# A transformer block with modulated norms: the first loads split, gates and FFN modulation moved behind the first group's projections

## What was changed

- The first loads are split. Half of batch 0 of x (group 0) comes first, then the first 512 of the 1536 columns of wmod (the attention's shift and scale), then Wq, Wk and Wv, then the other half of x, then the other 1024 columns of wmod. The x of batch 1 is issued ahead of W1.
- On TensorE the modulation products are cut in two: the attention's before the first transposes, the FFN's and the gates' behind projection 3 of group 0.
- On DVE the first half of the modulation comes right behind the first normalisation. The statistics of group 1 and `theta_in_turns` move behind `qkv_bias`, and the second half of the modulation stands with `gates`, between the second and the third `add_qk_row` of group 0.
- wmod lies in other parts of the ring of q, so some waits are added where a buffer is written again.

```diff
-        wm = q_ring[:, :, :, :].rearrange("p a t d -> p (a t d)")[:, 0:DC * 6 * D] \
-            .rearrange("p (k n) -> p k n", k=DC)
+        wm_a = q_ring[:, 0, TPG:ROWS, :].rearrange("p t d -> p (t d)").rearrange("p (k n) -> p k n", k=DC)
+        wm_b = q_ring[:, 1, :, :].rearrange("p t d -> p (t d)").rearrange("p (k n) -> p k n", k=DC)
         xn_rows = xn_b[0:BATCH, :, :].rearrange("p t d -> p (t d)")
...
             sp.dma_start(c8, c).then_inc(ld_c, 16)
-            sp.dma_start(wm, wmod.rearrange("(k p) n -> p k n", p=P)).then_inc(ld_wm, 16)
-            sp.dma_start(xr[:, 0, :, :], x_v[0]).then_inc(x_in, 16)
+            wmod_v = wmod.rearrange("(k p) n -> p k n", p=P)
+            sp.dma_start(xr[:, 0, 0:TPG, :], x_v[0, :, 0:TPG, :]).then_inc(x_half, 16)
+            sp.dma_start(wm_a, wmod_v[:, :, 0:2 * D]).then_inc(ld_wm, 16)
             for i, w in enumerate((Wq, Wk, Wv)):
...
                              w.rearrange("(k p) n -> p k n", p=P)).then_inc(ld_qkv, 16)
+            sp.dma_start(xr[:, 0, TPG:ROWS, :], x_v[0, :, TPG:ROWS, :]).then_inc(x_in, 16)
+            sp.dma_start(wm_b, wmod_v[:, :, 2 * D:6 * D]).then_inc(ld_wb, 16)
             sp.dma_start(wo_sb[:, :, :], Wo.rearrange("(k p) n -> p k n", p=P)).then_inc(ld_wo, 16)
...
             sp.dma_start(full_rows[:, 0:3, :].rearrange("b r d -> b (r d)"), full8).then_inc(rows_out, 16)
+            sp.wait_ge(x_in, 16)
+            sp.dma_start(xr[:, 1, :, :], x_v[1]).then_inc(x_in, 16)
             sp.wait_ge(wqkv_hi_s, 1)
...
             sp.dma_start(stage_w1, W1.rearrange("(k p) n -> p k n", p=P)).then_inc(ld_w1, 16)
-            sp.wait_ge(x_in, 16)
-            sp.dma_start(xr[:, 1, :, :], x_v[1]).then_inc(x_in, 16)
             sp.wait_ge(rows_out, 16)
...
                     gp.wait_ge(exp_s, TPG * H + 2 * pair + 2)
+                    if H == GPB:
+                        gp.wait_ge(mod_mm, 3)
                     gp.tensor_tensor(place, zq[:, t, 0:D], er[:, t, 0:D], ALU.add).then_inc(q_s, 1)
...
                     act.wait_ge(v_mm, 2 * H)
+                elif 2 <= H < AHEAD:
+                    act.wait_ge(v_mm, 2 * H - 2)
                 if H == 0:
-                    act.wait_ge(cst_s, 2)
+                    act.wait_ge(cst_s, 1)
                 act.activation(h[0][:, ch, :], banks[ch][:, :], ACT.Identity,
...
                     act.wait_ge(v_mm, 2 * AHEAD)
+                else:
+                    act.wait_ge(cst_s, 2)
+                    act.wait_ge(v_mm, 2 * AHEAD - 2)
                 act.activation(h2_hi[:, g, ch, :], banks[ch][:, :], ACT.Identity,
...
-            def modulation():
-
-                dve.wait_ge(mod_mm, 1)
-                dve.tensor_copy(modT[:, :, :, :].rearrange("p j k b -> p (j k b)"),
-                                Q[1][:, 0:4 * DC * BATCH]).then_inc(modT_s, 1)
-                dve.wait_ge(modT_s, 1)
-                for i, j in enumerate((1, 3)):
-                    dve.tensor_scalar(cst[:, :, CF + i * DC:CF + (i + 1) * DC].rearrange("p b k -> p k b"),
-                                      modT[:, j, :, :], 1.0, None, ALU.add).then_inc(cst_s, 1)
-                dve.wait_ge(cst_s, 2)
+            def modulation(i, bank):
+
+                dve.wait_ge(mod_mm, i + 1)
+                dve.tensor_copy(modT[:, 2 * i:2 * i + 2, :, :].rearrange("p j k b -> p (j k b)"),
+                                bank).then_inc(modT_s, 1)
+                dve.wait_ge(modT_s, i + 1)
+                dve.tensor_scalar(cst[:, :, CF + i * DC:CF + (i + 1) * DC].rearrange("p b k -> p k b"),
+                                  modT[:, 2 * i + 1, :, :], 1.0, None, ALU.add).then_inc(cst_s, 1)
...
-                dve.wait_ge(mod_mm, 2)
+                dve.wait_ge(mod_mm, 3)
                 link(dve.tensor_copy(g8, KV[0:BATCH, :]))
...
-                dve.wait_ge(x_in, 16 * b + 16)
+                if H == 0:
+                    dve.wait_ge(x_half, 16)
+                else:
+                    dve.wait_ge(x_in, 16 * b + 16)
                 for t in range(TPG):
...
             apply_a(0, 0, 0)
-            stats_a(1, 0, 1)
-            theta_in_turns()
+            modulation(0, Q[1][:, 0:2 * DC * BATCH])
             dve.wait_ge(wqkv_hi_s, 1)
...
                 .then_inc(wqkv_lo_s, 1)
-            modulation()
             hT_low(0, 0, 0, U, h_early[0])
...
             qkv_bias()
+            stats_a(1, 0, 1)
             apply_a(1, 0, 1)
+            theta_in_turns()
             for H in range(AHEAD):
...
                 if H == 0:
+                    modulation(1, Y[1][:, D + 4 * FC:D + 4 * FC + 2 * DC * BATCH])
                     gates()
...
                 pe.wait_ge(xn_a_s, TPG * H + TPG)
+                if 0 < H < AHEAD:
+                    pe.wait_ge(hT_lo_s, 2 * H)
                 for ch in range(DC):
...
             last.then_inc(turned, 1)
-            pe.wait_ge(silu_s, 1)
+            pe.wait_ge(ld_th, 64)
+            pe.transpose(Y[1][:, D:D + 4 * FC], th_rows, ident[0:4 * FC, 0:4 * FC]).then_inc(turned, 1)
+
+            def modulate(bank, w, offs):
+
+                pe.wait_ge(silu_s, 1)
+                for j, off in enumerate(offs):
+                    for ch in range(DC):
+                        at = (j * DC + ch) * BATCH
+                        for k in range(DC):
+                            last = pe.matmul(bank[:, at:at + BATCH], w[:, k, off + ch * P:off + (ch + 1) * P],
+                                             csil[:, k, :], start=(k == 0), stop=(k == DC - 1))
+                last.then_inc(mod_mm, 1)
+
             pe.wait_ge(ld_wm, 16)
-
-            for j, off in enumerate((0, D, 3 * D, 4 * D)):
-                for ch in range(DC):
-                    at = (j * DC + ch) * BATCH
-                    for k in range(DC):
-                        last = pe.matmul(Q[1][:, at:at + BATCH], wm[:, k, off + ch * P:off + (ch + 1) * P],
-                                         csil[:, k, :], start=(k == 0), stop=(k == DC - 1))
-            last.then_inc(mod_mm, 1)
-            pe.wait_ge(ld_th, 64)
-            pe.transpose(Y[1][:, 0:4 * FC], th_rows, ident[0:4 * FC, 0:4 * FC]).then_inc(turned, 1)
-
-            for i, off in enumerate((2 * D, 5 * D)):
-                for k in range(DC):
-                    last = pe.matmul(KV[0:BATCH, i * D:(i + 1) * D], csil[:, k, :], wm[:, k, off:off + D],
-                                     start=(k == 0), stop=(k == DC - 1))
-            last.then_inc(mod_mm, 1)
+            modulate(Q[1], wm_a, (0, D))
             transpose_a(0, U)
...
                 if H == 0:
+                    pe.wait_ge(ld_wb, 16)
+                    modulate(Y[1][:, D + 4 * FC:512], wm_b, (D, 2 * D))
+                    pe.wait_ge(silu_s, 1)
+                    pe.wait_ge(ld_wb, 16)
+                    for i, off in enumerate((0, 3 * D)):
+                        for k in range(DC):
+                            last = pe.matmul(KV[0:BATCH, i * D:(i + 1) * D], csil[:, k, :], wm_b[:, k, off:off + D],
+                                             start=(k == 0), stop=(k == DC - 1))
+                    last.then_inc(mod_mm, 1)
+                if H == 0:
+                    pe.wait_ge(modT_s, 2)
```

More of the change, by code:

```diff
@@ L160, in sem @@
             return ctx.enter_context(nc.semaphore(name))
+        x_half, ld_wb = sem("x_half"), sem("ld_wb")
         ld_c, ld_wm, ld_qkv, ld_rows, ld_th, ld_wo, ld_w1, ld_w2 = (
@@ L697, in theta_in_turns @@
                 dve.wait_ge(turned, 2)
-                link(dve.tensor_copy(th[:, 0:4, :].rearrange("p v f -> p (v f)"), Y[1][:, 0:4 * FC]))
+                link(dve.tensor_copy(th[:, 0:4, :].rearrange("p v f -> p (v f)"), Y[1][:, D:D + 4 * FC]))
                 link(dve.tensor_scalar(thi[:, :], th[:, 0, :], 1 / TURN, None, ALU.mult))
@@ L1079, in sum_kv @@
                 pe.wait_ge(v_s, 2 * H + pair + 1)
+                if H == 0 and pair == 0:
+                    pe.wait_ge(rows_s, 3)
                 start, stop = H % GPB == 0 and pair == 0, H % GPB == GPB - 1 and pair == 1
@@ L1114, in transpose_q @@
                 pe.wait_ge(q_sc, TPG * J + TPG)
+                if J == 0:
+                    pe.wait_ge(hT_lo_s, 2 * AHEAD)
                 for ch in range(DC):
@@ L1128, in attention_out @@
                     pe.wait_ge(mg_s, b + 1)
+                if J == 0:
+                    pe.wait_ge(cst_s, 3)
                 o = banks[pair]
```

## The computation

```python
mod = (silu(c) @ wmod).reshape(8, 6, 1, 256)
sa, ca, ga, sb, cb, gb = (mod[:, i] for i in range(6))
ga = (2 * (ga >= 0) - 1) * maximum(abs(ga), 0.25)
gb = (2 * (gb >= 0) - 1) * maximum(abs(gb), 0.25)
h = layernorm(x) * (1 + ca) + sa
x = x + ga * linear_attention(h)   # q,k = elu(h W + b) + 1; 16 heads; out @ Wo + bo
h = layernorm(x) * (1 + cb) + sb
x = x + gb * ffn(h)
# ffn: hid = h W1 + b1; imag = w_im * sin(theta + 0.1 hid)
#      phase = cos(theta) * w_re + sin(theta) * w_im
#      relu(hid + 0.1 * phase * imag) @ W2 + b2
```

## The kernel as it stood

| | |
|---|---|
| median of 3 runs | 724.99 us (723.72 to 725.04) |
| profiled execution, its own time | 723.75 us |
| its span in the trace | 722.0 us |
| PE busy | 672.1 us (93%) |
| DVE busy | 564.9 us (78%) |
| ACT busy | 458.9 us (64%) |
| POOL busy | 453.9 us (63%) |
| chain that ended last | PE 51%, DVE 25%, ACT 12%, issue 6%, POOL 4%, DMA 2% |

### One profiled run, no edit

The page is one execution under the profiler, slowest core; times in us unless marked ns, Lnnn a source line. Parts: engine busy times, 40 slices in busy tenths (PEclk is TensorE's granted clock), DMA queues, the critical chain, the costliest instruction groups (busy, mean ns, idle before and its releaser), DMA issues.

```text
span 722.0 us, 11698 instructions
## 1 busy us (share of the span) xinstructions
PE 672.1 (93%) x4133; PEld 596.4 (83%) x4133; DVE 564.9 (78%) x1110; ACT 458.9 (64%) x746; POOL 453.9 (63%) x515
## 2 busy tenths in 40 slices
PE   5885787999999999999999999999999999899995
PEld 4674665998998989898898989898998988798884
DVE  3755668978788878978888878978798866988974
ACT  1443726586776768585866768675967767556662
POOL 2036456567668777577667778677766775757552
PEclk9998868999999999999999999999999999999998
DMA  5340001001020200211020201111010101010000
GB/s 207 135 153 15 23 0 67 0 23 52 1 95 8 61 8 8 88 24 52 0 96 9 66 1 38 59 23 52 0 38 11 42 1 37 1 38 1 37 30 30
DMA packets 13146, 29.45 MB, mean 41 GB/s; under 512 B 1344, under 2 KB 8592, under 8 KB 12064
## 3 DMA queue, kind: packets, MB, share of 16 engines
q1 hardware_dynamic: 12944, 28.64, 11.8%
q10 hardware_dynamic: 144, 0.06, 0.0%
HBM read 20.25 MB, written 8.45 MB: 40 GB/s over the span
## 4 chain that ended last, share of the span: by engine, by line
PE 51%; DVE 25%; ACT 12%; issue 6%; POOL 4%; DMA 2%; DVEq 0%; SPq 0%; POOLq 0%; ACTq 0%
PE U L1033 5%; PE U L1031 5%; PE U L1032 5%; PE Y L1031 5%; PE Y L1032 4%; PE Y L1033 4%; PE Q L1033 3%; PE Q L1031 3%; PE Q L1032 3%; DVE a_lo L893 3%; ACT er L533 3%; DVE xn_b L866 3%; DVE wk L880 3%; DVE zv L904 2%; DVE hT_lo L787 2%
## 5 line engine op out<-in xcount | busy, mean ns | idle before, releaser
L429 POOL TENSOR_SCALAR wk<-wk,cst 128x512 f32<-128x512 f32 x128 | 92.8, 726 | 150.6 <-DVE wk L887 149.9
L1031 PE MATMUL Y<-w_hi,a_hi 128*128 128x256 f32 x512 | 147.3, 288 | 3.5 <-DVE a_lo L893 3.4
L1033 PE MATMUL Y<-w_hi,a_lo 128*128 128x256 f32 x512 | 144.8, 283 | 0.0
L1032 PE MATMUL Y<-w_lo,a_hi 128*128 128x256 f32 x512 | 144.6, 282 | 0.0
L578 ACT ACTIVATE nt<-U,cst 128x512 int32<-128x512 f32 x128 | 87.6, 685 | 67.2 <-PE U L1033 67.2
L584 ACT ACTIVATE wk<-wk,cst 128x512 f32<-128x512 f32 x128 | 92.5, 723 | 49.3 <-DVE wk L880 49.2
L887 DVE SCALAR_TENSOR_TENSOR wk<-wk,gcoef,U 128x512 f32<-128x512 f32 x128 | 94.3, 736 | 32.9 <-ACT wk L584 32.6
L893 DVE SCALAR_TENSOR_TENSOR a_lo<-wk,a_hi 128x512 fp32r<-128x512 f32 x128 | 109.1, 852 | 7.3 <-ACT a_hi L592 7.3
L1031 PE MATMUL U<-h_hi,w_hi 128*128 128x512 f32 x256 | 108.6, 424 | 4.5 <-DVE wk L887 2.9
L880 DVE SCALAR_TENSOR_TENSOR wk<-U,nt 128x512 f32<-128x512 f32 x128 | 87.1, 680 | 31.6 <-ACT nt L578 31.5
L1031 PEld LDWEIGHTS Y<-w_hi,a_hi 128*128 128x128 f32 x512 | 96.7, 189 | 9.9 <-DVE a_lo L893 6.0
(11 more groups left out here) (163 smaller groups left out, 1545.2 us busy)
## 6 DMA issues: line engine op xcount, KB each, us to landing
xr<-in_L_attn_x SPq DMA_DIRECT2D x8, 1024.0 KB, 4.8
out<-xr SPq DMA_DIRECT2D x16, 512.0 KB, 2.6
xr<-in_L_ffn_W SPq DMA_DIRECT2D x2, 1024.0 KB, 6.8
qk_b<-full_rows SPq DMA_DIRECT2D x7, 256.0 KB, 3.6
q_ring<-in_L_wmod SPq DMA_DIRECT2D x1, 1536.0 KB, 6.3
ga_b<-full_rows SPq DMA_DIRECT2D x8, 128.0 KB, 2.7
bv_b<-full_rows SPq DMA_DIRECT2D x8, 128.0 KB, 3.0
go_b<-full_rows SPq DMA_DIRECT2D x8, 128.0 KB, 3.6
```

The costliest lines, as they stand in the source:

```text
L429: gp.tensor_scalar(wk[:, f % 4, :], wk[:, f % 4, :], 1.0, cst[:, c // FC // GPB, FC + f:FC + f + 1], ALU.mult, ALU.add).then_inc(tb_s, 1)
L1031: pe.matmul(out, a[0], b[0], start=first, stop=False)
L1032: pe.matmul(out, a[0], b[1], start=False, stop=False)
L1033: return pe.matmul(out, a[1], b[0], start=False, stop=last)
```

## On the chip

Slower: a run takes 0.77% more time than it did.

The changed kernel took 729.41 us (median, 728.6 to 730.31) against 724.36 us for the kernel before in the same comparison: a ratio of 1.0077, 95% interval 1.0054 to 1.01. It is slower by about 5 us. The profiled execution took 729.86 us, its span grew from 722.0 to 728.1 us.

A forecast was written before the change was run, and what follows sets the result against it. Bound by a serial prologue chain, then a dense TensorE stage: projections 10 us earlier, first add 5 us earlier, third add 2.3 to 5.5 us later. Taking 2.8 us of loss gave 727.8 us, range 724.9 to 731.0 us.

The forecast's parts named there:

- the delay would pass to the end: From the third add the chain runs strictly through line 385 to line 367's reciprocal roots, with nothing to absorb the delay.
- the statistics would start early: Start of the kernel: with half of x loaded first, the statistics begin near 4.6 us instead of 10.59 us.
- the first add would come at about 22 us: First add of line 801 on DVE: about 22 us instead of 27.36, 5.3 us gained.
- the first projection, put near 16 us: Head on TensorE: first projections near 16 us instead of 25.66, as half of line 1197's products and the gate products leave.
- The statistics and normalisation of group 1 and the theta steps: DVE work before the first add: about 7 us, with GpSimd's part.
- The late products: 16 modulation and 8 gate products behind projection 3 of the first group: 3.6 to 6.9 us, gates starting at 32.4 to 35.6.
- the fast end of the forecast: Late products at line 1249's pace (119 ns each) and half the early gate time: 3.6 us.
- The third add was forecast for 38 to 41 us: Third add on DVE, behind modulation and gates: 38 to 41 us against 35.56, 2.3 to 5.5 us later.
- The sum: Projections 10 us earlier, first add 5 us earlier, third add 2.3 to 5.5 us later; 2.8 us taken, giving 727.8 us.
- the head's gain: Before the first add: 10 us earlier to the projections, of which 5.3 us gained at the first add.
- The strongest way to the other side: First add by 18 us and fast products: gates start 2 us earlier, time near 723 us; no separate chance given.

## Afterwards

### Why the prediction was right, and where a term was mis-sized

**The main cause.** VectorE works its program in order. The gates stood between the second and the third add of the q/k bias row (`add_qk_row`, one add per tile of 128 rows) of group 0, the first 512 rows, already before; the change puts the FFN modulation there too, and the products of both on TensorE now come behind the last projection of that group. VectorE stood idle for 6.98 us and then 1.42 us for those products, then spent 4.1 us on the gates (36.13 to 40.23 us), about as long as before, and only then went on to the third add, at about 41.6 us instead of 35.56. With the modulation and the gates moved on VectorE alone, behind those adds, the kernel took 722.14 us, 7.3 us less than the changed kernel. With the products moved on TensorE alone, ahead of the last two projections, the first wait fell to 1.67 us and the kernel took 724.09 us, no different from before (723.99 us in that comparison). Taking the wait away or shortening it, either way, takes away the loss.

**That the delay would pass to the end: right.** The forecast was that nothing behind the third add absorbs the delay. The add is 6 us later, the reciprocal roots of group 2 are 5.97 us later (51.40 against 45.43 us), the normalisation of group 3 as well (69.97 against 64.00 us), and the span is 6.1 us longer. The chain explains it: the feature maps need the third and the fourth add, GpSimd's reciprocal roots (for the norm) of group 2 stand behind the feature maps in its program, and the normalisation of that group needs the roots.

**That the statistics would start early: right, a little too early.** The forecast was 4.6 us, it was 5.71 us, against 10.59 us before. But the chain at the start no longer waited for x, as the next step shows.

**That the first add would come at about 22 us: mis-sized, and this is the step that failed.** It came at 26.05 us, so the gain was 1.3 us and not 5.3 us; the first projection, put near 16 us, came at 20.37 us. The forecast had no term for a wait that the change adds on TensorE: the turn (a transpose) of four small FFN inputs, theta, w_re, w_im and b1, now stands ahead of the first modulation products, and these inputs, of 4 KB each, landed late. The chain of waits of the changed kernel (start us, us, what):

```profile
4.15 4.62 DMA nt<-in_L_ffn_b
8.77 0.04 issue
8.81 0.31 PE Y L1212
9.12 3.51 PE Q L1221 x16
12.63 1.80 PE U L1066 x8
14.44 3.99 PE Y L1233 x8
```

Up to the bias products the head is bound by TensorE here: the last of the four lands at 8.77 us, then come the products, the transposes, and the bias products. Transposes, bias products and first projection in the timelines, of the kernel before and then of the changed one:

```profile
18.16 1.09 PE L1051 MATMUL U<-ident,xn_a 128*128 128x128 f32 x8
...
20.96 2.75 PE L1214 MATMUL Y<-xr,modT 128*8 128x512 f32 x8 [1.71 <-DVE modT L723]
...
25.66 0.50 PE L1031 MATMUL Q<-wqkv_hi,h_hi 128*128 128x512 f32 x1
```

```profile
12.49 1.95 PE L1066 MATMUL U<-ident,xn_a 128*128 128x128 f32 x8
...
14.37 4.05 PE L1233 MATMUL Y<-xr,modT 128*8 128x512 f32 x8
...
20.37 0.51 PE L1044 MATMUL Q<-wqkv_hi,h_hi 128*128 128x512 f32 x1
```

The same work took 0.86 and 1.30 us longer, and the forecast has no term for that either. With the turn moved behind the transposes the products started at 7.17 us, the first add came at 23.56 us, and the kernel took 727.3 us. So 2.5 of the 4 us that were missing at the first add go with that turn (the bias products were also shorter there, 3.20 us). For the other 1.5 us no run has a change that takes them away; the slower transposes and bias products that were left there, 1.95 and 3.20 us, come to 1.3 us over the kernel before. The statistics and normalisation of group 1 and the theta steps, which now stand before the first add on VectorE, then took from 19.46 to 26.05 us, 6.6 us against a forecast of 7: that term was right.

**The late products: the fast end of the forecast held.** For the products of the FFN modulation and the gates, between 3.6 us and 6.9 us were allowed; from their start at 32.42 us to the start of the gates at 36.13 us it was 3.7 us. The third add was forecast for 38 to 41 us and came at about 41.6 us: the late first add outweighed the fast products.

**The sum.** 727.8 us was forecast and 729.41 us was measured: the direction held, the mechanism of the delay held, and the time lies in the range. But a loss of 2.8 us was taken where 5.05 us came, because the head's gain was put 4 us too high. The third add was to be 2.3 to 5.5 us late and was 6 us late, so the range held by its width. With the head as forecast the third add would have come at about 37.6 us, an estimate (41.6 less the missing 4 us) that is still 2 us later than before.

**The strongest way to the other side**, a time near 723 us, asked for a first add by 18 us and for products at the fast pace. The products were fast; the first add was 8 us away. What brought the time down to 722.14 us in the end was the other order on VectorE, with the first add still at 26.21 us. The kernel before had a median of 723.99 us in that comparison, with single executions from 722.06 us, so this is a small gain in the median and hardly one over its fastest execution.

### What to carry to other kernels

When work is moved to a later place on the engine that produces it, move what consumes it on the in-order engines as well, or the consumer becomes a wait in front of everything behind it; look for the first instruction after it that the chain goes through. When loads are reordered so that one lands first, list what every engine waits for ahead of that data's use: here a transpose of four 4 KB inputs held back the products whose columns had been brought forward. A gain at the head is worth only what is left of it at the first step that the later chain hangs on.

### What the runs showed of the hardware

A small load issued amid large ones took long to land in the changed kernel: the 8 KB of c, first in the queue, took 1.55 us from issue to landing, while the last of the four 4 KB loads (b1, issued at 4.15 us) took 4.62 us with the DMA engines at a busy share of 1.03 from 7 to 13 us. It was issued by another engine (ScalarE) than the large ones (SyncE). The Trainium skill, "DMA: Bandwidth & Descriptors", section "Queues, rings and completion order", says that each DMA engine takes turns between the queues that have work for it; the two durations agree with such sharing, though no row shows the turns themselves.

TensorE's first work in the changed kernel ran at about half the pace although the profile gives a granted clock of 1.00 for 7 to 20 us: eight transposes took 1.95 us at 12.49 us, after the engine had been idle for 5.99 us up to 8.81 us, and 1.04 us at 24.72 us; sixteen 128x8 products took 3.58 us at 9.05 us and 1.85 us at 32.42 us. In the kernel before, the 32 modulation products at the start had the slow pace too (6.97 us, 218 ns each), but its transposes took 1.09 us, so there the slow stretch was over before them. The Trainium skill, "TensorE: Matmul & The Clock Gate", Part 1, says that the clock is 1.2 GHz by default and 2.4 GHz once the engine is busy. The ratios of 1.9 agree with the two levels, the granted clock of the rows does not, and no run settles which of the two is right there; the time lost is read from the durations.

Some steps of VectorE and GpSimd were slow side by side. With the gates moved behind the statistics of group 2, their first steps fell beside GpSimd's adds. From the timeline of that kernel:

```profile
37.85 2.51 POOL L389 TENSOR_TENSOR kf<-zq,er 128x512 f32<-128x512 f32 x2 [15.03 <-ACT er L541]
...
38.78 0.65 DVE L751 COPY wk<-KV 8x512 f32<-8x512 f32 x1
39.46 1.18 DVE L752 TENSOR_SCALAR wk<-wk 8x512 f32<-8x512 f32 x1
...
40.32 3.15 POOL L399 TENSOR_TENSOR q_ring<-zq,er 128x512 f32<-128x512 f32 x2
...
40.67 1.65 DVE L753 TENSOR_TENSOR wk<-wk 8x512 f32<-8x512 f32 x1
...
42.36 1.39 DVE L754 TENSOR_SCALAR wk<-wk 8x512 f32<-8x512 f32 x1
```

The last three of VectorE's steps took 0.41, 0.68 and 0.41 us in the changed kernel, where GpSimd was idle, and GpSimd's two adds of line 399 took 2.52 us there and 3.15 us here. Not every pair is slowed: the copy at 38.78 us took 0.65 us (0.68 in the changed kernel), and the adds beside it 2.51 us (2.53). The Trainium skill, "Trainium Architecture — The Big Picture", section "What this means for kernel authors", says that these two engines share a port under an exclusive lock; the rows agree that both can be slowed, and show nothing of the lock.
